# Local block of a transformer: the transfers of rearranged values wait for the values product two tiles back, and go behind the step's refills

**Trace summary.** The page is one execution under the profiler, slowest core; times in us unless marked ns, Lnnn a source line. Parts: engine busy times, 40 slices in busy tenths (PEclk is TensorE's granted clock), DMA queues, the critical chain, the costliest instruction groups (busy, mean ns, idle before and its releaser), DMA issues. The chain is left out here.

```text
span 4278.2 us, 151283 instructions
## 1 busy us (share of the span) xinstructions
PE 3950.0 (92%) x66376; PEld 2888.7 (68%) x66376; DVE 3287.6 (77%) x4155; ACT 2637.3 (62%) x3184; POOL 2977.4 (70%) x3649
## 2 busy tenths in 40 slices
PE   8999969999999999999878887799999999999997
PEld 5655657777777777777633333577777777777775
DVE  4535568888888888888668884688888888888885
ACT  4424436667767666666537774367667767667664
POOL 2202158889888888888634440788888988888884
PEclk9999989999999999999979998899999999999998
DMA  4304332333233323322100000332333333233221
GB/s 152 126 10 141 110 92 79 80 94 84 79 87 86 86 76 87 88 69 73 40 11 1 1 1 1 110 84 78 87 79 86 89 82 89 74 87 84 75 68 37
DMA packets 169727, 316.93 MB, mean 74 GB/s; under 512 B 39336, under 2 KB 43056, under 8 KB 166640
## 3 DMA queue, kind: packets, MB, share of 16 engines
q1 hardware_dynamic: 153520, 241.18, 20.8%
q0 software_dynamic: 15552, 66.07, 5.0%
HBM read 92.03 MB, written 20.05 MB: 26 GB/s over the span
## 5 line engine op out<-in xcount | busy, mean ns | idle before, releaser
L695 PE MATMUL psum<-loc_w_hl,loc_z_lo 128*128 128x512 f32 x1152 | 513.9, 446 | 39.5 <-DMA loc_w_hl<-parted 26.0
L1191 DVE TENSOR_REDUCE loc_ssq<-loc_sq 128x16 f32<-128x1024 f32 x384 | 464.6, 1210 | 24.2 <-POOL loc_rn L1074 24.2
L936 ACT ACTIVATE loc_sq<-psum 128x1024 f32<-128x1024 f32 x192 | 196.5, 1024 | 457.1 <-PE psum L697 452.0
L1078 POOL TENSOR_TENSOR loc_rc_k<-loc_rc_k,loc_rs_k 128x1024 f32<-128x1024 f32 x192 | 454.1, 2365 | 18.7 <-DVE loc_rs_k L1205 18.7
L1078 POOL TENSOR_TENSOR loc_rc_q<-loc_rc_q,loc_rs_q 128x1024 f32<-128x1024 f32 x192 | 459.1, 2391 | 0.0
L696 PE MATMUL psum<-loc_w_hl,loc_z_hi 128*128 128x512 f32 x1152 | 455.8, 396 | 2.1 <-issue 2.1
L1186 DVE TENSOR_TENSOR loc_rc_q<-psum,loc_rot 128x1024 f32<-128x1024 f32 x192 | 235.0, 1224 | 289.1 <-ACT loc_sq L931 159.9
L697 PE MATMUL psum<-loc_w_hl,loc_z_hi 128*128 128x512 f32 x1152 | 455.7, 396 | 0.2 <-issue 0.2
L792 PE MATMUL psum<-loc_PT,loc_V 64*64 64x32 f32 x24576 | 405.1, 220 | 7.3 <-issue 6.7
L792 PEld LDWEIGHTS psum<-loc_PT,loc_V 64*64 64x64 f32 x24576 | 381.2, 135 | 33.7 <-issue 10.1
L1097 POOL TENSOR_TENSOR loc_prob<-loc_prob,loc_recip 128x1024 f32<-128x1024 f32 x192 | 365.4, 1903 | 43.6 <-DVE loc_recip L1228 43.5
(11 more groups left out here) (198 smaller groups left out, 9616.7 us busy)
## 6 DMA issues: line engine op xcount, KB each, us to landing
loc_V<-loc_V SPq DMA_DIRECT2D x1152, 128.0 KB
loc_V<-loc_V SPq DMA_DIRECT2D x672, 64.0 KB
loc_w_hl<-parted POOLq DMA_DIRECT2D x72, 512.0 KB, 4.4
parted<-moe_halves POOLq DMA_DIRECT2D x18, 1024.0 KB, 5.2
moe_spread<-moe_gates SPq DMA_DIRECT2D x64, 256.0 KB, 4.0
moe_raw<-in_wqkv POOLq DMA_DIRECT2D x18, 512.0 KB, 6.3
moe_w<-in_moe_w SPq DMA_DIRECT2D x32, 256.0 KB, 3.3
loc_wo<-in_wo SPq DMA_DIRECT2D x12, 512.0 KB, 5.1
```

Source lines behind the costliest of these rows:

```text
L695: pe.matmul(M.bank[bank + g], z_lo[:, r, tokens], w[:, 0, cols], start=True, stop=False)
L1078: pool.tensor_tensor(rc, rc, rs[:, :], ALU.add).then_inc(added, 1)
L1191: dve.tensor_reduce(ssq[:, a:a + HEADS], heads(sq[:, :]), AX_X, ALU.add).then_inc(totalled, 1)
```

**Timings so far.**

| what | value |
| --- | --- |
| time, median of 3 runs | 4272.27 us (4267.4 to 4280.25) |
| the profiled execution: its own time, its span | 4279.95 us, 4278.2 us |
| mean granted TensorE clock | 0.971 of full speed |
| busy over the span: PE, DVE, ACT, POOL | 92%, 77%, 62%, 70% |
| busy in 960 to 1280 us (first local block): PE, DVE, ACT, POOL | 310.63, 279.21, 222.47, 285.36 us of 320 |
| one step, from one start of L813 to the next (1006.30, 1022.46 us) | 16.2 us |
| DMA engines' share of the span that packets of the hardware queue took | 20.8% |
| sync queue, V2 transfers: count | 1,824 in 192 tiles |

**Task.**

```python
for i in range(DEPTH):                       # DEPTH = 6
    x = attn_layer(shift_tokens(x), Wqkv[i], q_scale[i], k_scale[i], Wo[i]) + x
    x = ffn_layer(shift_tokens(x), ln_g[i], ln_b[i], W1[i], b1[i], W2[i], b2[i]) + x

def local_attention(q, k, v):                # 16 heads of 64, windows of 32 queries
    bq, bk, bv = (t.reshape(b, h, nw, w, d) for t in (q, k, v))
    bk2, bv2 = look(bk), look(bv)            # each window beside the one before it: 64 keys
    sim = jnp.einsum('bhwie,bhwje->bhwij', bq, bk2) * QK_SCALE
    attn = jax.nn.softmax(jnp.where(mask, -jnp.finfo(sim.dtype).max, sim), -1)
    return jnp.einsum('bhwij,bhwje->bhwie', attn, bv2)
```

**Patch.** The transfers of tile t wait for one thing more, `pv_full` of tile t-2, that is for the values product of that tile. Within a step they now come last in the sync queue, behind the refills and the load of scales. The transfers themselves, and what every other engine waits for, are the same.

```diff
--- before.py
+++ after.py
@@ -625,6 +625,8 @@
 
                 i, b = t % TILES, (L * TS + t) % KEPT
                 sp.wait_ge(v_ready, upto(L, t))
+                sp.wait_ge(pv_full, upto(L, t - 2))
+                sp.sem_inc(sp_passed, 1)
                 for c in range(2):
                     r = 64 * c
                     for w in range(1, TILES):
@@ -659,13 +661,13 @@
                     load_vec(L, 0, FBLK + 1, lin_bias_loaded)
 
             def step(L, n, live, later):
-                load_values(L, n)
                 if later:
                     refill(L, n)
                 if n == 1 and live(n):
                     sp.wait_ge(tables_ready, L * 4 + 4)
                     sp.sem_inc(sp_passed, 1)
                     load_scales(L + 1)
+                load_values(L, n)
 
             load_scales(0)
             load_wo(0)
```

**Outcome.** About level: a run takes 0.44% less time than it did.

The changed kernel took 4260.19 us (median of 8 runs, 4250.28 to 4269.21) beside 4278.5 us for the kernel before (8 runs, 4267.4 to 4287.27): a ratio of 0.9956, with a 95% interval of 0.9940 to 0.9971. It is faster by 0.44%, or 18.3 us. The profiled executions span 4259.6 us and 4278.2 us, 18.6 us apart, so the two traces show the whole difference.

A forecast was written before the change was run, and what follows sets the result against it. The prediction took TensorE to set the pace inside the local block. From 4272 us it took 7 us for the "issue" waits and added 0 to 2 us for the drain: 4266 us, range 4240 to 4286.

The forecast's parts named there:

- Late data: V2 transfers in the local block: delayed some 13.5 us, about 8 us of slack before the V copy; no wait.
- the drain at the end: Shorter steps at the end: no wait above 1 or 2 us expected; 0 to 2 us added to the sum.
- The strongest way to a slower kernel: Transfers slow beside weight loads and projections, V copy waits: 0.15 us a step makes 4300 us; chance of slower 0.16.
- The refills: Sync queue: refills go ahead of the transfers, their conditions met about when the product is, so they hold nothing back.
- The collision: Transfers running up to the scores may cause TensorE's "issue" waits: up to 25.8 us return, more likely some 7 us.
- the wait for GpSimd's scaled q: TensorE's wait in the local block: 79.5 us, hanging on GpSimd's arithmetic, claimed to stay.

**Why the prediction was right in its direction and range, and where its sum failed.**

**Main cause of the outcome.** The sync queue's transfers of rearranged values no longer run while TensorE computes the scores. Those products (192, each of 128 small matmuls with 128 weight loads) took 333.9 us before and 303.8 us after, 30.1 us less, while the span fell by 18.6 us (time 4278.5 to 4260.19 us, ratio 0.9956, 0.9940 to 0.9971). With the new order of the queue alone the scores stayed at 338.5 us and the time at 4284.11; with the transfers held so that they begin just ahead of the scores it was 341.2 us and 4295.83. With no transfers at all the scores took 310.0 us. How a transfer makes TensorE stand still is not shown.

**How near the forecast was.** The forecast was 4266 us, within a range of 4240 to 4286, and the kernel took 4260.19. That nearness is in part luck: the sum started from 4272 us, the median of three runs, where eight gave 4278.5, and it took off 6 us where 18.3 came off. The outcome held to be likeliest, a time within 0.3% (chance 0.53), did not come; 0.44% faster is the one given 0.31.

**What bounds the kernel.** The prediction took TensorE as the pace setter of the local block. That held: its time at the scores came through to the end, less what it then waited for others.

**Late data.** The prediction gave the transfers 13.5 us of delay and 8 us of slack until the V copy two tiles on, and expected nobody to wait. That held: in the trace they begin 12.3 us behind their V copy, where they had begun at once, and with 2.3 us to land 10 us of slack stay (medians; the least is 6.8 us). No wait names them in either trace, and the last V copy and the last values product lie 38.8 us apart, against 39.5 before, so the drain at the end, for which 0 to 2 us had been added, cost nothing. The strongest way to a slower kernel, V copies that wait, did not come.

**The refills.** The prediction said that the refills of the small weights, which now go ahead of the transfers in the queue, hold nothing back. That held: 188 of the 192 groups of transfers waited last for the values product. What the prediction did not see is how much this order is worth: with the wait alone, transfers ahead of the refills, TensorE waited ten times for the refilled feed-forward weights w1 (25.2 us), its mean granted clock in the profile was 0.963 against 0.972 with the whole change, and the kernel took 4312.82 us.

**The collision.** Here the sum failed. The prediction named the collision, that transfers which run up to the scores cause their "issue" waits (waits with nothing to wait for), but priced it at a third of 25.8 us, 7 us. It looked at waits alone. The idle time fell by 13.3 us, which is half of it, and the busy time of the same products fell by 16.8 us more: an ordinary one took 1.594 us with transfers under it and 1.485 us without, and short holes between matmuls count as busy in such a group. The page before had this number: 307.9 us over 192 products is 1.60 us each. The prediction had read one step, which is one of the undisturbed ones: it has only eight transfers, all issued before its scores, which took 1.49 us. (The transfer at 1017.31 that it calls the seventh is the eighth and last.)

**What is given back.** The prediction said that the wait for GpSimd's scaled q, 79.5 us, stays, and had no term for others. TensorE waited 5.0 us more for it and 7.9 us more for VectorE's gated hidden values (12.8 us against 4.9). 12.9 us of the 30.1 went this way. The two misses have opposite signs; with them 7 us become 17.2, near the measured 18.3.

**Is the new place free?** With no transfers at all the kernel took 4267.74 us (0.9981 of the kernel before, 0.9966 to 0.9996), no better than the change; that kernel also lacks one wait of TensorE in each step, which moves its holes, so a cost of a few us is not ruled out. Put behind the scores, under the values product, they cost that product 14.2 us, and the kernel took 4269.92 us. The place that the change picks, under the value and q projections and the turns, is the one of those tried where no cost was seen.

**What to carry to other kernels.**

A transfer for which nobody waits can still cost TensorE time, when it is issued under a product of many small matmuls. Compare the duration of the same product with and without such transfers beneath it, over all steps and not in one, and not only the waits; and try the transfers under large matmuls. When a wait is added in a queue, move it behind everything in that queue that somebody needs soon: the same wait was worth 0.44% in one place and cost 0.8% in the other. Of what a product gains, subtract what the next engines' chains will take back: here 13 of 30 us.

**What the runs showed of the hardware.**

Transfers slow small matmuls without sharing their data or their memory. With copies from device memory to device memory in the same place the typical scores product took 1.579 us, against 1.594 with the real transfers and 1.485 with none.

The products lose time in two forms: a small loss of up to 0.3 us, typically 0.11, and long holes. V2 is the buffer that the transfers of rearranged values write.

The small loss goes with the issuing of these transfers, and not with busy DMA engines as such. Take the scores products of all eight traces in whose second half the DMA engines were at least 40% busy. Of the 513 under which a V2 transfer (or its copy from memory to memory) was being issued, 389 took 0.04 to 0.3 us too long and 81 more than that. Of the 50 under which none was, mostly with weights on their way, none had the small loss, 41 were undisturbed and 9 had a long hole. This is a count in traces; no run separated the issuing from the kind of packets. Nor is the loss spread over the product: in the 78 products before the change that took 1.55 to 1.65 us, the matmuls were 2 ns late at the 64th and 111 ns at the 128th (means), in a few short stops of the second half. It came without any instruction packet nearby too (53 products, median 1.600 us). The typical values product took 2.068 us in every kernel, also where the transfers were issued under it.

The long holes stand at fixed places in TensorE's stream of instructions. In the seven kernels with the same program for TensorE, 181 holes over 0.5 us in the scores and values products stand at 61 places, and a tile that has one in several kernels has it after the same number of matmuls; tile 99 has it after 110 in all seven. Fewer waits ahead of them moved them by about as many instructions. Which of the places become holes, and how long, differs between kernels and executions.

They also go with a queue of their own. This is its line in the page of the changed kernel:

```profile
q8 instruction: 526, 8.62, 0.9%
```

526 packets of 8.62 MB are 16.4 KB each. Before the change all 25 scores products longer than 1.9 us had such a packet begin between 3 us ahead of them and their end, as 131 of the 192 did in all; after it, 14 of 14, and 144 of 192; in the other six kernels, 140 of 141. The Trainium skill, in "Runtime: NRT & Kernel Launch", section "Instruction fetch mechanics", says that instructions are refilled in blocks of 16 KiB, 256 instructions, over a DMA queue that the sequencer drives itself, and that the cost of crossing a boundary is mostly hidden. The size agrees with the trace. By an estimate from that section's 256, TensorE's 66,376 matmuls and as many weight loads would be 519 such blocks, near the 526. "Mostly hidden" does not agree for these products: in the kernel before 28 of 192 lost 34.6 us. That TensorE stands still there for its next block of instructions fits all of this, but is inferred from the places and the packets. Why transfers make it worse is open: the instruction packets themselves took no longer before the change than after it (median 1.08 and 1.06 us).

A wait of 3.03 us for w1, ahead of which TensorE had been busy for 3.40 of 6.80 us, was followed by a stretch of 6.8 us at a mean granted clock of 0.75, so that wait of TensorE cost more than its length. Over the layer changes the line that waits cost 35.6 us more, for 25.2 us of waits. All ten waits for w1 (2.0 to 3.1 us) had a stretch at the lower level beside their end.
